# Centring x1 in place and 512-column matmuls in half of the tiles of the second product

### What does this kernel compute?

```python
x = x + layernorm(x) @ (W1 * (mask > 0)).T                 # 4096 x 4096, mask in 32 x 32 blocks
h = layernorm(x)
logits = h @ W_router.T                                     # 8 experts, the best 2 are kept
combine = top2(softmax(logits)), normalised to sum 1
lora = sum over experts e: combine[:, e] * (h @ A[e].T) @ B[e].T * 2
x = x + (h @ W_base.T + b_base + lora)
```

### What was edited?

From output tile 5 on, the odd tiles of the second product up to 29, and the last tile 31, take x1 - mean as their moving operand, which is written into the space of x (X); they need no column sum. Tiles 5, 7, ... 29 use two matmuls of 512 columns per block, tile 31 pieces of 512, 256 and 256 columns. The other tiles stay at three matmuls of 342 columns of x1. VectorE centres 18 of the 32 blocks, GpSimd 14. nbc now holds -mean, and the order in which a tile is taken out of PSUM is (psum + nbc * column sum) * rbc + x1, also in the first product. Staging for the output, LoRA's operands and the router's values move from X to the space of the mask and of the squares; two output buffers are left of four.

```diff
-NST = 4
+NST = 2
+NR = 5
+NV = 18
-        bp = xflat[:, 8192:8192 + D]
-        hw = xflat[:, 12288:12288 + TC]
-        cexp = xflat[:, 13824:13824 + T]
-        yst = [xflat[:, 16384 + 2048 * i:16384 + 2048 * (i + 1)].bitcast(F32) for i in range(NST)]
+        bp = mkflat[:, D:2 * D]
+        yst = [mkflat[:, 2048 * i:2048 * (i + 1)].bitcast(F32) for i in range(NST)]
+        cexp = sqflat[:, 0:T]
+        hw = sqflat[:, 2 * T - TC:2 * T]
+        def halves2(slot):
+            return psl[slot][:, 0:T]
+        def centred(n):
+            return n >= NR and n % 2 == 1
+        LAST = ((0, 512), (512, 768), (768, 1024))
...
 GpSimd, behind the issue of the weights of tile n:
+                if n in (3, 4, 5):
+                    g.wait_ge(sCa, 8)
+                    for kt in range(NV + 5 * (n - 3), min(NV + 5 * (n - 2), NT)):
+                        g.tensor_tensor(X[:, kt, 0:T], X1[:, kt, 0:T], nbc[:, 0:T], op=ALU.add).then_inc(sXg, 1)
...
 VectorE, factors:
-                own(v.scalar_tensor_tensor(nmr_t, mean_t, -1.0, rstd_t, op0=ALU.mult, op1=ALU.mult))
+                own(v.tensor_single_scalar(nmean_t, mean_t, -1.0, op=ALU.mult))
 VectorE, first product:
-                own(v.scalar_tensor_tensor(uu_[:, 0:T], nbc[:, 0:T], colsum(slot), X[:, n, 0:T],
-                                           op0=ALU.mult, op1=ALU.add))
-                v.tensor_tensor(as3(tt_[:]), pieces3(slot), as3(rbc[:]), op=ALU.mult).then_inc(sEv, 1)
+                v.scalar_tensor_tensor(as3(tt_[:]), as3(nbc[:]), colsum(slot), pieces3(slot),
+                                       op0=ALU.mult, op1=ALU.add).then_inc(sEv, 1)
+                v.wait_ge(sEv, n + 1)
+                own(v.tensor_tensor(uu_[:, 0:T], tt_[:, 0:T], rbc[:, 0:T], op=ALU.mult))
...
-                v.tensor_tensor(X1[:, n, 0:T], tt_[:, 0:T], uu_[:, 0:T], op=ALU.add).then_inc(sX1, 1)
+                v.tensor_tensor(X1[:, n, 0:T], uu_[:, 0:T], X[:, n, 0:T], op=ALU.add).then_inc(sX1, 1)
 VectorE, second product:
+            def centre(lo, hi):
+                for kt in range(lo, hi):
+                    v.tensor_tensor(X[:, kt, 0:T], X1[:, kt, 0:T], nbc[:, 0:T], op=ALU.add).then_inc(sXv, 1)
...
+            centre(0, 3)
             v.wait_ge(sCm, 1)
...
+            centre(3, 8)
             for n in range(NT - 1):
...
-                own(v.scalar_tensor_tensor(uu_[:, 0:T], nbc[:, 0:T], colsum(slot), X1[:, n, 0:T],
-                                           op0=ALU.mult, op1=ALU.add))
-                v.tensor_tensor(as3(tt_[:]), pieces3(slot), as3(rbc[:]), op=ALU.mult).then_inc(sFe, 1)
-                v.wait_ge(sFe, n + 1)
+                if not centred(n):
+                    v.scalar_tensor_tensor(as3(tt_[:]), as3(nbc[:]), colsum(slot), pieces3(slot),
+                                           op0=ALU.mult, op1=ALU.add).then_inc(sFe, 1)
+                    v.wait_ge(sFe, n + 1)
+                    own(v.tensor_tensor(uu_[:, 0:T], tt_[:, 0:T], rbc[:, 0:T], op=ALU.mult))
+                else:
+                    v.tensor_tensor(uu_[:, 0:T], halves2(slot), rbc[:, 0:T], op=ALU.mult).then_inc(sFe, 1)
+                    v.wait_ge(sFe, n + 1)
...
+                if n == 0:
+                    centre(8, 13)
+                elif n == 1:
+                    centre(13, NV)
 TensorE:
+            def mm2(slot, i, kt, start):
+                for h in range(2):
+                    t.matmul(halves2(slot)[:, 512 * h:512 * (h + 1)], lhs(i, kt), X[:, kt, 512 * h:512 * (h + 1)],
+                             start=start, stop=False, skip_group_check=True)
...
                     for kt in range(NT):
-                        mm3(slot, i, kt, X1, kt == 0, False)
+                        if not centred(n):
+                            mm3(slot, i, kt, X1, kt == 0, False)
+                        else:
+                            if n == NR and kt < NV:
+                                t.wait_ge(sXv, kt + 1)
+                            elif n == NR:
+                                t.wait_ge(sXg, kt + 1 - NV)
+                            mm2(slot, i, kt, kt == 0)
...
+                    elif centred(n):
+                        for h in range(2):
+                            ins = lora_b_at(n, 512 * h, 512 * h, 512 * (h + 1))
+                        ins.then_inc(sF, 1)
                 else:
-                    for c in (2, 0, 1):
+                    for p, (lo, hi) in enumerate(LAST):
                         for kt in range(NT):
-                            t.matmul(piece(slot, c), lhs(i, kt), X1[:, kt, PC * c:PC * (c + 1)],
+                            t.matmul(psl[slot][:, 512 * p:512 * p + hi - lo], lhs(i, kt), X[:, kt, lo:hi],
                                      start=(kt == 0), stop=False, skip_group_check=True)
-                        lora_b(n, c).then_inc(sF, 1)
+                        lora_b_at(n, 512 * p, lo, hi).then_inc(sF, 1)
```

More of the change, by code:

```diff
@@ L72, in build_core_program @@
         x1flat = X1[:].rearrange("p a c -> p (a c)")
-        xflat = X[:].rearrange("p a c -> p (a c)")
-        ln2f = xflat[:, 0:8192].bitcast(F32)
+        mkflat = MK[:].rearrange("p a c -> p (a c)")
+        sqflat = sq[:].rearrange("p a c -> p (a c)")
         ln1f = x1flat[:, 16 * TC:16 * TC + 1024].bitcast(F32)
-        ssb = [ln1f[:, 0:512], ln2f[:, 0:512]]
+        ssb = [ln1f[:, 0:512], mkflat[:, 0:1024].bitcast(F32)]
         bdf, idf = cst[:, 0:128], cst[:, 128:256]
@@ L79, in build_core_program @@
         bias, wr32 = cst[:, 292:324], cst[:, 324:580]
-        bp = xflat[:, 8192:8192 + D]
-        hw = xflat[:, 12288:12288 + TC]
-        cexp = xflat[:, 13824:13824 + T]
-        yst = [xflat[:, 16384 + 2048 * i:16384 + 2048 * (i + 1)].bitcast(F32) for i in range(NST)]
+        bp = mkflat[:, D:2 * D]
+        yst = [mkflat[:, 2048 * i:2048 * (i + 1)].bitcast(F32) for i in range(NST)]
+        cexp = sqflat[:, 0:T]
+        hw = sqflat[:, 2 * T - TC:2 * T]
         mean_t = tok[:, 0:8]
         rstd_t = q32[:, 0:8]
-        nmr_t = q32[:, 8:16]
+        nmean_t = q32[:, 8:16]
         var_t = tok[:, 24:32]
@@ L129, in build_core_program @@
         sHw = e(nc.semaphore("lora_hw_ready"))
+        sXv = e(nc.semaphore("x1_tile_centred_by_vector"))
+        sXg = e(nc.semaphore("x1_tile_centred_by_gpsimd"))
         sF = e(nc.semaphore("second_product_tile_done"))
@@ L160, in prog_sync @@
             last = NT - 1
-            for i, (lo, hi) in enumerate(((684, 1024), (0, 342), (342, 684))):
+            for i, (lo, hi) in enumerate(LAST):
                 y.wait_ge(sY, last + 1 + i)
@@ L337, in evict1_psum @@
                     v.wait_ge(sX1, n)
-                own(v.scalar_tensor_tensor(uu_[:, 0:T], nbc[:, 0:T], colsum(slot), X[:, n, 0:T],
-                                           op0=ALU.mult, op1=ALU.add))
-                v.tensor_tensor(as3(tt_[:]), pieces3(slot), as3(rbc[:]), op=ALU.mult).then_inc(sEv, 1)
+                v.scalar_tensor_tensor(as3(tt_[:]), as3(nbc[:]), colsum(slot), pieces3(slot),
+                                       op0=ALU.mult, op1=ALU.add).then_inc(sEv, 1)
+                v.wait_ge(sEv, n + 1)
+                own(v.tensor_tensor(uu_[:, 0:T], tt_[:, 0:T], rbc[:, 0:T], op=ALU.mult))
             def evict1_sum(n):
-                v.wait_ge(sEv, n + 1)
-                v.tensor_tensor(X1[:, n, 0:T], tt_[:, 0:T], uu_[:, 0:T], op=ALU.add).then_inc(sX1, 1)
+                v.tensor_tensor(X1[:, n, 0:T], uu_[:, 0:T], X[:, n, 0:T], op=ALU.add).then_inc(sX1, 1)
             v.memset(onesf[:], 1.0)
@@ L350, in prog_vector @@
             v.memset(rbc[:], 0.0)
+            v.memset(nbc[:], 0.0)
             v.memset(X[:, :, T:TC], 1.0)
@@ L420, in prog_vector @@
             v.wait_ge(sCa, 8)
-            own(v.tensor_tensor(as3(tt_[:]), pieces3(0), as3(rbc[:]), op=ALU.mult))
-            v.scalar_tensor_tensor(uu_[:, 0:T], nbc[:, 0:T], colsum(0), tt_[:, 0:T],
+            v.scalar_tensor_tensor(as3(tt_[:]), as3(nbc[:]), colsum(0), pieces3(0),
                                    op0=ALU.mult, op1=ALU.add).then_inc(sAe, 1)
             v.wait_ge(sAe, 1)
+            own(v.tensor_tensor(uu_[:, 0:T], tt_[:, 0:T], rbc[:, 0:T], op=ALU.mult))
+            centre(0, 3)
+            v.wait_ge(sCm, 1)
             v.memset(hw[:, T:TC], 0.0)
-            v.wait_ge(sCm, 1)
             v.tensor_tensor(hw[:, 0:512], uu_[:, 0:512], pS[:], op=ALU.mult)
             v.tensor_tensor(hw[:, 512:T], uu_[:, 512:T], pM[:], op=ALU.mult).then_inc(sHw, 1)
+            centre(3, 8)
             for n in range(NT - 1):
@@ L436, in prog_vector @@
                     v.wait_ge(sHw, 1)
-                own(v.scalar_tensor_tensor(uu_[:, 0:T], nbc[:, 0:T], colsum(slot), X1[:, n, 0:T],
-                                           op0=ALU.mult, op1=ALU.add))
-                v.tensor_tensor(as3(tt_[:]), pieces3(slot), as3(rbc[:]), op=ALU.mult).then_inc(sFe, 1)
-                v.wait_ge(sFe, n + 1)
+                if not centred(n):
```

(30 more changed lines are left out.)

### Where does the old version spend its time?

The page is one execution under the profiler, slowest core; times in us unless marked ns, Lnnn a source line. Parts: engine busy times, 40 slices in busy tenths (PEclk is TensorE's granted clock), DMA queues, the critical chain, the costliest instruction groups (busy, mean ns, idle before and its releaser), DMA issues.

```text
span 1023.1 us, 15370 instructions; the slowest of 8 cores (1020.7 to 1023.1 us)
## 1 busy us (share of the span) xinstructions
PE 970.5 (95%) x6684; PEld 628.3 (61%) x6684; DVE 430.3 (42%) x488; ACT 74.7 (7%) x79; POOL 85.0 (8%) x125
## 2 busy tenths in 40 slices
PE   0757999999999999999999999999999999999998
PEld 0224666666666666666666666666666666666665
DVE  3005766666556755676524322222222212221223
ACT  1650100000000000000002000000000000000000
POOL 7001111100110011000000000000000000000000
PEclk9898999999999999999999999999999999999999
DMA  9999999999999999999558377655665566556611
GB/s 142 169 162 168 171 172 168 167 169 147 147 146 145 148 144 146 147 147 143 84 73 124 53 134 123 101 106 106 122 109 102 103 121 117 97 103 118 120 46 42
DMA packets 36739, 129.22 MB, mean 126 GB/s; under 512 B 2496, under 2 KB 2880, under 8 KB 36672
## 3 DMA queue, kind: packets, MB, share of 16 engines
q0 software_dynamic: 31632, 111.16, 73.2%
q1 hardware_dynamic: 5040, 17.08, 4.2%
HBM read 222.60 MB, written 16.78 MB: 234 GB/s over the span
## 4 chain that ended last, share of the span: by engine, by line
PE 91%; another core or an unknown queue 5%; DMA 2%; DVE 1%; issue 1%; POOL 0%; ACT 0%; DVEq 0%; ACTq 0%; POOLq 0%
PE pslot L464 87%; DMA W<-w_in 2%; PE pslot L591 1%; PE pslot L616 1%; PE pstat L483 1%; DVE W L303 0%; PE pmisc L477 0%; DVE MK L274 0%; DVE W L291 0%; PE pstat L509 0%; DVE uu__52 L338 0%; DVE MK L263 0%; DVE MK L275 0%; POOL MK L171 0%
## 5 line engine op out<-in xcount | busy, mean ns | idle before, releaser
L464 PE MATMUL pslot<-X,W 128*128 128x342 bf16 x6144 | 921.6, 309 | 16.1 <-DMA X<-xt_in 13.8
L464 PEld LDWEIGHTS pslot<-X,W 128*128 128x128 bf16 x6144 | 596.3, 98 | 329.4 <-issue 28.4
L437 DVE SCALAR_TENSOR_TENSOR uu__52<-nbc,pslot,X 128x1024 f32<-128x1024 f32 x31 | 40.0, 1290 | 313.3 <-PE pslot L591 313.3
L338 DVE SCALAR_TENSOR_TENSOR uu__52<-nbc,pslot,X 128x1024 f32<-128x1024 f32 x32 | 41.3, 1290 | 123.5 <-PE pslot L464 117.8
L303 DVE TENSOR_TENSOR W<-W,mb 128x4096 bf16<-128x4096 bf16 x30 | 68.8, 2293 | 7.7 <-DVE mb L300 5.0
L243 ACT ACTIVATE sq<-X 128x1024 bf16<-128x1024 bf16 x32 | 33.8, 1057 | 414.0 <-DVE X L344 414.0
L209 POOL DMA_DIRECT2D W<-w_in x32 | 22.8, 714 | 444.2 <-PE pslot L591 389.1
L171 POOL DMA_DIRECT2D MK<-mk_in x31 | 22.4, 722 | 345.9 <-DVE ms L269 285.2
L443 DVE SCALAR_TENSOR_TENSOR X<-tt__51,cst,uu__52 128x1024 f32<-128x1024 f32 x31 | 39.8, 1284 | 5.1 <-DVE tt__51 L439 4.7
L263 DVE TENSOR_TENSOR MK<-MK 128x2048 bf16<-128x2048 bf16 x31 | 37.8, 1219 | 8.0 <-DMA MK<-mk_in 8.0
L340 DVE TENSOR_TENSOR tt__51<-pslot,rbc 128x1026 f32<-128x1026 f32 x32 | 39.3, 1227 | 3.3
(11 more groups left out here) (101 smaller groups left out, 155.2 us busy)
## 6 DMA issues: line engine op xcount, KB each, us to landing
W<-w_in POOLq DMA_DIRECT2D x62, 1024.0 KB, 12.9
MK<-mk_in POOLq DMA_DIRECT2D x31, 1024.0 KB, 11.9
yt_out<-X SPq DMA_DIRECT2D x31, 512.0 KB, 8.3
X<-xt_in POOLq DMA_DIRECT2D x16, 512.0 KB, 38.6
W<-w_in POOLq DMA_DIRECT2D x8, 256.0 KB, 70.5
MK<-mk_in POOLq DMA_DIRECT2D x2, 512.0 KB, 60.7
W<-a_in POOLq DMA_DIRECT2D x1, 1024.0 KB, 10.2
X<-b_in POOLq DMA_DIRECT2D x1, 1024.0 KB, 16.7
```

Source lines behind the costliest of these rows:

```text
L338: own(v.scalar_tensor_tensor(uu_[:, 0:T], nbc[:, 0:T], colsum(slot), X[:, n, 0:T], op0=ALU.mult, op1=ALU.add))
L437: own(v.scalar_tensor_tensor(uu_[:, 0:T], nbc[:, 0:T], colsum(slot), X1[:, n, 0:T], op0=ALU.mult, op1=ALU.add))
L464: ins = t.matmul(piece(slot, c), lhs(i, kt), src[:, kt, PC * c:PC * (c + 1)], start=start, stop=stop, skip_group_check=True)
```

### How fast was the old version?

| | |
|---|---|
| time, median of 3 runs | 1025.48 us (1025.44 to 1025.87) |
| time of the profiled execution | 1024.66 us |
| span of its slowest core | 1023.1 us (cores 1020.7 to 1023.1) |
| TensorE busy with matmuls | 970.5 us, 95% of the span |
| VectorE busy | 430.3 us, 42% |
| ScalarE, GpSimd busy | 74.7 us, 85.0 us |
| second product, 860 to 960 us: TensorE busy | 100.00 of 100.00 us, granted clock 1.00 |
| second product, 860 to 960 us: VectorE busy | 25.80 us |
| DMA, issue to landing: an output tile, a weight tile | 8.3 us, 12.9 us (medians) |
| chain that ended last | 91% TensorE |

### Faster or slower?

Run time went up by 0.59%.

The changed kernel takes 1031.6 us (median of 5, 1031.25 to 1032.45) where the kernel before takes 1025.48 us in the same comparison: ratio 1.0059, 95% interval 1.0048 to 1.0069, 6.1 us slower. The profiled execution has 1031.6 us, and the span of its slowest core is 1030.1 us. Ratios leave out the executions in which one die ran at a lowered clock (three of the 15 of the kernel before that ran beside the experiments).

What follows compares the result with a forecast made beforehand. TensorE was taken to bound the second product, running without a gap. From 1025.5 us, 2.9 for the 512-column tiles and 0.3 for the shorter end were subtracted, giving 1022.3 us, range 1021.0 to 1024.8.

Steps and rivals of the forecast that it cites:

- the shorter end: Last tile: last piece has 256 columns instead of 342, so multiplication and addition behind the last matmul shrink, saving 0.3 us.
- what is added lies off the path: Second product: VectorE's 18 centred tiles, about 1.2 us each in batches of five or fewer, fit between evictions, costing nothing.
- GpSimd as a danger: Before tile 5: 6 us additions on GpSimd would delay its weights, ending near 1029 us; chance of slower overall 0.11.
- two output buffers suffice: Output staging: two buffers instead of four are enough, as a store lands in 8.3 us and the tile period is 14.5.
- TensorE without a gap: Second product: TensorE sets the pace without a gap and VectorE waits for it; an ordinary tile takes 14.54 us.
- The gain of the 512-column tiles: 13 odd tiles, 429 blocks: two 512-column matmuls replace three of 342, saving 2.2 to 3.7 us, 2.9 in the middle.

### Why was the prediction wrong?

The prediction was 1022.3 us, with the change faster; the measured time is 1031.6 us, slower than the 1025.48 us before.

**The cause.** The centring additions on VectorE and GpSimd held each other up. In the changed kernel an addition took 2.9 us in the mean on GpSimd, and on VectorE up to 3.2 us while GpSimd worked too, against 2.0 and 1.2 us alone. So a batch of five that VectorE does between two evictions took 15.19 us and not 5.76, tile 1 left PSUM too late, and TensorE stood still for 6.43 us ahead of tile 3 (0.60 us ahead of tile 2). Its clock fell to 1.2 GHz in that time, and tile 3 ran 1.87 us longer for it. By the distance of starts the two waits lost 7.35 us, with the clock 9.2 us in all; the 512-column tiles, the shorter end and a smaller last store gave back some 3.2. Two runs show it. With VectorE doing all 32 additions and GpSimd none, every addition took 1.22 us, TensorE did not wait there, and the kernel was 0.33% faster than before. With the same 18 and 14 additions but GpSimd's begun when VectorE had done its own, the wait was gone as well and the kernel was 0.29% faster.

**The step that failed** is the sentence that what is added lies off the path, with VectorE's 18 additions "at about 1.2 us each" in batches "that fit between evictions". The 1.2 us was taken from a multiplication that reads one operand from PSUM, while GpSimd only issued transfers. The centring additions read both operands from the on-chip memory, and the change puts GpSimd's additions into the same 50 us; nothing measured before had a price for that. What the runs showed in its place is some 3.0 us for each addition while GpSimd adds too, 15.19 us for a batch of five, longer than a tile of 14.54 us. The batches would have fitted at 1.2 us: with VectorE doing all 32 additions alone a batch of five took 5.76 us and tile 1 left PSUM in time.

**GpSimd as a danger** was seen, but in another place. The prediction feared that an addition might take 6 us there and hold back the weight loads. It took 2.9 us, no matmul of the second product waited for weights, and the harm came through what the additions did to VectorE. That the 1029 us given for that danger lie near the measured time is chance. That two output buffers suffice held: a store landed in 9.6 us (median), and TensorE waited in the second product for the two PSUM slots alone.

**TensorE without a gap** was taken for granted, and with it the clock of 1.00. The wait brought a second bill of 1.87 us that no count of matmuls has.

**The gain of the 512-column tiles** was right: 2.2 to 3.7 us were forecast, 2.9 in the middle, and pairs of tiles shortened by 0.19 us make 2.5 us. The part of a matmul that is not columns was 4.0 ns at 512 columns and 4.4 ns at 342, where by the column it would have been 6.6; so most of it does belong to the matmul. With the changed kernel's odd tiles put back to three matmuls of 342 columns, and nothing else, the ratio to the kernel before rose from 1.0059 to 1.0086, and the time behind tile 0 by 2.45 us in the mean of the eight cores. **The shorter end** was forecast at 0.3 us and measured 0.23 us. With VectorE alone doing the additions the ratio of 0.9967 makes 1022.1 us of 1025.48, where 1022.3 us was forecast: the forecast sum held for a kernel in which the two engines do not meet. That it came so close is in part luck, as the tiles brought 0.4 us less than its middle value and the smaller last store 0.5 us that it did not have.

How the engines meet is told by the trace in part: VectorE's operations with two operands in the on-chip memory were stretched (additions, the multiplication by 1/deviation, the last sum), and those that read one of two operands from PSUM were not (1.28 us beside GpSimd's additions, 1.29 us else). The Trainium skill, "SBUF — State Buffer", section "Who interferes with whom", says that a VectorE instruction with two inputs in SBUF contends with a GpSimd instruction that reads SBUF, since its second input comes through the shared read interface. The traces agree, with up to 3.16 us for an addition of VectorE beside GpSimd's and 1.22 us without. That this interface is the reason was not tested apart, by additions with other operands, and is argued only.

### What carries over to other kernels?

Do not price a split of elementwise work over VectorE and GpSimd by adding up both engines: where both read two operands from the on-chip memory, here two additions side by side took about 3.0 us, hardly less than the 3.2 us of one after the other. Look at what stands behind the batch in VectorE's queue: if it is the operation that frees TensorE's next PSUM slot, the batch must fit into a tile period at the slow price, or the two engines' work must lie apart in time. A wait of TensorE is to be counted with the clock that it may lose: here 1.87 us on top of 6.43, and nothing on top of 0.60.

### What was not expected of the hardware?

In the run with GpSimd's additions put later, one multiplication of VectorE lasted 16.62 us where 1.23 us is usual, and on the other seven cores 16.62 to 16.64 us: it began at 616.08 us amid GpSimd's additions and ended at 632.70, about 1 us after the last of them, past the end of one row of five and a whole row of four, though GpSimd issued a weight load in between (622.71 to 623.45 us). GpSimd lost nothing in that stretch, 8.13 us for four additions. Beside the first five additions of GpSimd in the same run, one tile earlier, the same multiplication took 1.45 us and the sum behind it 2.76 us. In the changed kernel an addition took some 3 us on either engine, and neither was shut out. What decides between these two ways was not found out.
